# Queries and keys kept on chip by parity-masked key parts, and the experts' weights scaled on ScalarE

## The chip, the cores and the metric

The kernel runs on the 8 cores of one Trainium2 chip. Every core works on 4 of the 32 sequences and talks to no other core. The time is device microseconds of the slowest core, the median of several runs; lower is better.

## The reference, cut to what matters

The input x is (32, 128, 256), the context has the same shape. Four sublayers follow each other, all in fp32:

```
x = x + tanh(g_xattn[0]) * cross(layernorm(x), ctx)       # 16 heads of 16; q, k with bias; softmax(q k / 4) v, then Wo
x = x + tanh(g_ffn[0])   * ragged(layernorm(x))           # 8 heads of 32; a second layernorm; q, k, v with bias
x = x + tanh(g_xattn[1]) * layernorm(x) * decayed sums of ctx * ctx
x = x + tanh(g_ffn[1])   * relative_and_experts(layernorm(x))
   # 16 heads of 16, scores q k + q p[shift]; p = position table @ wp, shifted by i - j;
   # then a layernorm, a router (top 4 of 32 gates), and all 32 experts:
   # moe = sum over e of gate_e * relu(x2 @ keys_e) @ values_e,  keys_e 256 x 128, values_e 128 x 256
```

Products in plain fp16 would not be exact enough: a product of two fp32 numbers is made of fp16 parts, high*high + high*low + low*high, where low is what high leaves over.

## The kernel before, in words

A core has B = 4 sequences of S = 128 tokens, D = 256 features in KT = 2 halves of 128. The work is a list of 12 steps: (cross, b), (ragged, b), (relative, b) for b = 0 to 3. A step n has 4 units of 4 heads (2 units in the ragged layer). Its stages: `norm` (VectorE, with `rstd` on GpSimd), `input_T` (transposes on TensorE, copied by ScalarE), `qk` (`queries_keys`, line 708 by the helper `proj_T`), `high` and `low` (fp16 parts, ScalarE `high_parts` at lines 939 and 943, VectorE `low_parts` at lines 1130 and 1135), `v` and `copy_v`, and for each unit `scores` (lines 782, 786), `max` (lines 1164, 1167), `exp` (lines 963, 965), `transpose` (line 795), `copy_pT`, `values` (line 806); then `out` (line 821) and `update`.

Heads lie side by side on the partitions of a query or key tile, 16 or 32 rows each. To get four heads' scores separately the kernel does two different things. In the cross and ragged layers `mask_keys` (line 1152, VectorE) writes copies of the keys' two parts in which only one head's rows are not zero, and `scores` runs three 128-row products of 512 columns, four heads side by side in the columns. In the relative layer `store_parts` (lines 560 to 565) writes the parts to a scratch tensor in DRAM and `load_stack` (line 574) reads them back so that four terms of 16 rows stand above each other on 64 partitions: one 64-row product gives a head's whole score. `rel_products` (line 769) does the same against the position table, which makes the same trip once (`store_positions`, `load_positions`). The position products leave by ScalarE (`rel_copy`, line 954), go to a second scratch tensor and come back shifted (`store_rel`, `load_shifted`).

The experts' weights come in 16 chunks of 2 experts. A chunk has two parts, keys and values. Each is staged by SP's queue (lines 552, 553), multiplied by a power of two on GpSimd (`scale_chunk`, line 651), rounded to fp16 by ScalarE (`split_high`, line 999), and GpSimd writes what is left over (`split_low`, line 658). All this lies beside the attention layers. The experts run in two groups of two sequences, 16 pairs each: `hidden` (line 868), `hid_high` (line 1019), `hid_low` (line 1231), `outputs` (line 889), `added` (line 1244).

The order of each engine's work is written by a planner, `timetable()`: every stage has an engine, a cost in ns, inputs and banks that it takes and frees; the planner simulates, and picks by urgency (the longest way to the end, with an offset `HASTE` for each step). Weights have little urgency and fill gaps. The engines then run their lists in this order and wait on semaphores. PSUM: one bank for queries and keys, scores in two, position products in one (`REL_BANK`), so a position product waits for the copy of the last.

## Time and profile before

| | |
|---|---|
| median of 3 runs | 315.93 us (313.36 to 316.17) |
| profiled execution | 313.25 us |
| its span on the slowest core (7) | 311.5 us |
| spans of the cores | 303.6 to 311.5 us |
| TensorE busy | 248.2 us (80%), 1824 matmuls |
| VectorE busy | 230.8 us (74%) |
| ScalarE busy | 152.4 us (49%) |
| GpSimd busy | 108.1 us (35%) |
| moved by DMA | 33.18 MB, mean 107 GB/s |
| granted TensorE clock | 0.863 in the mean of the core |

The profile is of one execution. "Busy" counts an engine's instructions, not its waits for semaphores. The granted clock is what TensorE was allowed, as a share of 2.4 GHz; at 0.5 it runs at 1.2 GHz, and a mean between the two says how much of a stretch was spent at each. An fp32 matmul is recorded as two records.

### The profile page before, as it was taken

How to read it: one execution, taken by the hardware profiler on the slowest of the kernel's cores; microseconds unless marked ns; L12 is line 12 of the kernel's file. 1: busy time of each engine (PE TensorE's matmuls, PEld its weight loads, DVE VectorE, ACT ScalarE, POOL GpSimd, SP SyncE). 2: the span in 40 equal slices, each digit the busy share in tenths (PEclk: the TensorE clock that was granted, in tenths of full speed). 3: DMA queues.
4: the chain of work that ended last, by engine and by line, in shares of the span. 5: the costliest groups of instructions: out<-in, count | busy, mean ns of one | idle time of the engine just before them, and what ended most of it. 6: DMA issues, size and time to landing. Idle time of an engine off the chain costs nothing.

```text
span 311.5 us, 5888 instructions; the slowest of 8 cores (303.6 to 311.5 us)
## 1 busy us (share of the span) xinstructions
PE 248.2 (80%) x1824; PEld 180.1 (58%) x1824; DVE 230.8 (74%) x710; ACT 152.4 (49%) x543; POOL 108.1 (35%) x155
## 2 busy tenths in 40 slices
PE   0674699695795747957788957799999999999994
PEld 0663466364563425733536533467767877888883
DVE  1677949997899988474632677446879999988886
ACT  2226559587557365433576783742347613222220
POOL 3239502588677678765652042100000011000000
PEclk9988979999979955885756795559999999999999
DMA  4997000275622041486887866430054000100000
GB/s 139 261 345 238 3 0 2 64 141 113 158 67 69 22 115 39 114 254 201 227 231 209 249 179 192 137 102 0 2 170 137 3 2 0 35 0 3 2 0 34
DMA packets 42781, 33.18 MB, mean 107 GB/s; under 512 B 2432, under 2 KB 41600, under 8 KB 42624
## 3 DMA queue, kind: packets, MB, share of 16 engines
q1 hardware_dynamic: 42320, 32.74, 37.4%
q8 instruction: 15, 0.25, 0.3%
q10 hardware_dynamic: 432, 0.08, 0.1%
q14 instruction: 14, 0.11, 0.1%
HBM read 21.28 MB, written 11.53 MB: 105 GB/s over the span
## 4 chain that ended last, share of the span: by engine, by line
PE 43%; DVE 24%; DMA 11%; issue 9%; ACT 8%; SPq 2%; POOL 1%; DVEq 0%; ACTq 0%
PE bank L868 13%; PE bank L889 11%; PE bank L708 5%; DMA shape_constants<-in_fixed 4%; DVE qk_stack L1152 3%; DVE neg_max L1167 3%; PE bank L795 3%; PE bank L821 2%; DVE t L1244 2%; ACT probs L965 2%; PE bank L769 2%; DMA rel_scratch<-rel_rows 2%; DMA qk_stack<-qk_scratch 2%; ACT probs L963 2%; DMA rel_shifted<-rel_scratch 2%
## 5 line engine op out<-in xcount | busy, mean ns | idle before, releaser
L1244 DVE SCALAR_TENSOR_TENSOR t<-bank,gate,t 128x256 f32<-128x256 f32 x124 | 53.0, 476 | 5.5 <-PE bank L889 5.3
L889 PE MATMUL bank<-vals_hi,ctxT 128*128 128x256 f16 x256 | 49.7, 277 | 1.0 <-DVE t L1244 0.5
L1019 ACT ACTIVATE ctxT<-bank 128x512 f16<-128x512 f32 x32 | 19.1, 597 | 57.8 <-PE bank L889 36.4
L965 ACT ACTIVATE probs<-bank,neg_max 128x128 f32<-128x128 f32 x96 | 33.9, 368 | 23.4 <-DVE neg_max L1167 20.3
L628 POOL TENSOR_TENSOR var<-mean_var,eps 128x1 f32<-128x1 f32 x28 | 6.8, 241 | 97.9 <-DVE mean_var L1058 97.4
L889 PE MATMUL bank<-vals_lo,ctxT 128*128 128x256 f16 x128 | 35.4, 276 | 0.0
L795 PE MATMUL bank<-shape_constants,probs 128*128 128x128 f32 x160 | 29.7, 317 | 3.0 <-ACT probs L963 2.7
L954 ACT ACTIVATE rel_rows<-bank 128x512 f32<-128x512 f32 x32 | 18.9, 592 | 23.2 <-PE bank L769 22.4
L1231 DVE SCALAR_TENSOR_TENSOR ctxT<-bank,ctxT 128x512 f16<-128x512 f32 x32 | 21.9, 684 | 10.2 <-ACT ctxT L1019 10.1
L889 PEld LDWEIGHTS bank<-vals_hi,ctxT 128*128 128x128 f16 x256 | 25.5, 100 | 6.5 <-issue 2.4
L795 PEld LDWEIGHTS bank<-shape_constants,probs 128*128 128x128 f32 x160 | 22.3, 164 | 10.4 <-issue 4.0
L868 PE MATMUL bank<-x2T_hi,keys_hi 128*128 128x256 f16 x128 | 25.4, 281 | 1.1 <-DVE ctxT L1231 1.1
L868 PE MATMUL bank<-x2T_hi,keys_lo 128*128 128x256 f16 x128 | 25.4, 282 | 0.0
L868 PE MATMUL bank<-x2T_lo,keys_hi 128*128 128x256 f16 x128 | 25.4, 282 | 0.0
L963 ACT ACTIVATE probs<-rel_shifted,neg_max 128x128 f32<-128x128 f32 x64 | 24.8, 392 | 1.3 <-DVE neg_max L1164 0.7
L1164 DVE CUSTOM_DVE_ANT_0 rel_shifted<-bank,rel_shifted 128x128 f32<-128x128 f32 x64 | 14.7, 286 | 12.8 <-DMA rel_shifted<-rel_scratch 12.3
L769 PE MATMUL bank<-pos_stack,qk_stack 64*128 64x256 f16 x64 | 16.0, 342 | 9.3 <-ACT rel_rows L954 6.2
L1173 DVE COPY probsT<-bank 128x512 f32<-128x512 f32 x28 | 19.0, 684 | 5.1 <-PE bank L795 4.3
L1167 DVE TENSOR_REDUCE neg_max<-bank 128x4 f32<-128x512 f32 x24 | 16.2, 681 | 5.1 <-PE bank L786 5.0
L965 ACT ACTIVATION_READ_ACCUMULATOR probs<-bank,neg_max 128x1 f32 x96 | 19.8, 206 | 0.0
L806 PE MATMUL bank<-probsT,v 128*32 128x128 f32 x320 | 17.3, 310 | 1.2 <-DVE yT L1185 0.6
L658 POOL TENSOR_TENSOR vals_lo<-vals_staged,vals_hi 128x512 f16<-128x512 f32 x12 | 14.1, 1174 | 10.9 <-ACT vals_hi L999 10.9
(146 smaller groups left out, 545.4 us busy)
## 6 DMA issues: line engine op xcount, KB each, us to landing
rel_scratch<-rel_rows SPq DMA_DIRECT2D x16, 512.0 KB, 3.5
rel_shifted<-rel_scratch SPq DMA_DIRECT2D x16, 256.0 KB, 3.8
keys_staged<-in_keys SPq DMA_DIRECT2D x24, 128.0 KB, 4.2
vals_staged<-in_values SPq DMA_DIRECT2D x12, 256.0 KB, 4.8
qk_stack<-qk_scratch SPq DMA_DIRECT2D x4, 512.0 KB, 5.5
cross_weights<-in_cross_weights SPq DMA_DIRECT2D x2, 512.0 KB, 8.8
ragged_weights<-in_ragged_weights SPq DMA_DIRECT2D x1, 1024.0 KB, 14.4
relative_weights<-in_relative_weights SPq DMA_DIRECT2D x2, 512.0 KB, 9.1
```

The source lines that it names most:

```text
L769: ins = nc.tensor.matmul(bF[:, i * RELP:(i + 1) * RELP], stack[half(p), batch(n) % STACKS, 0, r, t, :], pos[half(p), r, t, :], start=True, ...
L795: ins = nc.tensor.transpose(banks[pT_bank(k)][:, i * S:(i + 1) * S], pr[:, k % 2, i, :], m["ident"])
L868: ins = nc.tensor.matmul(banks[hidden_bank(q)][:, j * width:(j + 1) * width], keys[kp][:, k, CHUNK * c + j, :], x2p[xp][:, k, group * widt ...
L889: ins = nc.tensor.matmul(banks[bank][:, t * D:(t + 1) * D], hT[q % 2][hp][:, j * width + t * P:j * width + (t + 1) * P], vals[vp][:, e, :] ...
L954: nc.scalar.activation(relrow[:, u % 2, 2 * i:2 * i + 2, :], bF[:].rearrange("p (h r) -> p h r", h=2), ACT.Copy).then_inc(rel_copied, 1)
L963: ins = nc.scalar.activation(pr[:, k % 2, i, :], bd[:, u, i], ACT.Exp, scale=-1.0, bias=nmax[:, k % 2, i:i + 1], accum_out=sums[:, b, h:h ...
L965: ins = nc.scalar.activation(pr[:, k % 2, i, :], banks[score_bank(k)][:, i * S:(i + 1) * S], ACT.Exp, bias=nmax[:, k % 2, i:i + 1], accum_ ...
L1019: nc.scalar.activation(hT[q % 2][0], banks[hidden_bank(q)][:], ACT.Relu).then_inc(h_hi, 1)
L1167: nc.vector.tensor_reduce(nmax[:, k % 2], banks[score_bank(k)][:].rearrange("p (h s) -> p h s", h=4), AX, ALU.max, negate=True).then_inc(m ...
L1173: nc.vector.tensor_copy(prT[:, k % 2], banks[pT_bank(k)][:].rearrange("p (h s) -> p h s", h=4)).then_inc(pT_copied_dve, 1)
L1231: nc.vector.scalar_tensor_tensor(hT[q % 2][1], banks[hidden_bank(q)][:], 0.0, hT[q % 2][0], ALU.max, ALU.subtract).then_inc(h_ready, 1)
L1244: nc.vector.scalar_tensor_tensor(acc[:, b], part, own, acc[:, b], ALU.mult, ALU.add).then_inc(y_added, 1)
```

## The change

**Keys and queries.** The relative layer's trip through DRAM and the masked copies of the other two layers both go. All layers now keep two tiles for each step, 4 steps deep (`SLOTS = 4`): `queries` with a high and a low part, and `own_keys` with a high and a low part, each in two copies: in one the rows of the heads of odd number are zero, in the other those of even number. ScalarE writes the two high copies in reading PSUM, with the parity mask as scale; VectorE writes the low ones with the mask as a factor. The position table is kept the same way. A product then takes the 32 partitions that hold two heads (64 in the ragged layer, whose heads have 32 rows) and gives both heads, side by side in the columns. Three passes make a score instead of one stacked product. A unit's heads now lie in one row group in both halves, so `members` changes, and `values` is done for two units at once in the cross and relative layers, with `probsT` 4 deep instead of 2.

**Bias.** Queries' and keys' bias was added in the fp16 parts. It now enters by products: the bias columns are transposed once on TensorE, cut into high and low parts, and each projection of 128 columns gets two products of 8 rows more.

**Scaling.** `scale_chunk` leaves GpSimd; ScalarE's `split_high` scales in place first, waits for itself, and then rounds.

The planner's costs of the changed stages change with them; `HASTE` and the offsets stay.

```
-            add("pool", "scale", c, i, 1120, [("stage", c, 0)])
-            add("act", "split_high", c, i, 530, [("scale", c, i)] + ...)
+            add("act", "split_high", c, i, 1060, [("stage", c, 0)])
...
-        for part in range((2, 1, 0)[layer]):
-            add("dve", "mask", n, part, 800, ...)
-        if rel:
-            add("sp", "store", n, 0, 1950, ...)
-            add("sp", "load", n, 0, 500, ...)
...
-                    add("pe", "rel", n, h, 220, [("load", n, 0), ("pos_load", 0, 0), ("rel_copy", *half)])
+                    add("pe", "rel", n, h, 650, [("low", n, 0), ("pos_low", 0, 0), ("rel_copy", *half)])
...
-            add("pe", "scores", n, u, 240 if rel else 700, ...)
+            add("pe", "scores", n, u, 650, [("low", n, 0)] + ...)
...
+            if layer == RAGGED or u % 2:
+                add("pe", "values", n, u, 450 if layer == RAGGED else 900, ...)
...
+                pool.wait_ge(ident_loaded, 16)
+                nc.gpsimd.tensor_copy(bias_rows[:], m["ident"][0:8, 0:8].unsqueeze(2).to_broadcast([8, 8, S])).then_inc(bias_rows_set, 1)
...
+                        for part in range(2):
+                            ins = nc.tensor.matmul(ps[:, t, :], bias_parts[:, part], bias_rows[:, 4 * kind(n) + 2 * i + t], start=False, stop=(part == 1))
...
+                terms = ((0, 0), (0, 1), (1, 0))
...
                 def rel_products(n, h):
-                    for i, (r, t, p, head) in enumerate(members(n, h // 2)[2 * (h % 2):2 * (h % 2) + 2]):
-                        ins = nc.tensor.matmul(bF[:, i * RELP:(i + 1) * RELP], stack[half(p), batch(n) % STACKS, 0, r, t, :], pos[half(p), r, t, :], start=True, stop=True)
+                    rows = rows_of_unit(n, u)
+                    for i, (part, pos_part) in enumerate(terms):
+                        ins = nc.tensor.matmul(bF[:].rearrange("p (q r) -> p q r", q=2), queries[rows, n % SLOTS, part, t, :], pos[rows, pos_part, :, t, :], start=(i == 0), stop=(i == 2))
...
                 def scores(n, u):
+                    for t in range(KT):
+                        for i, (part, key_part) in enumerate(terms):
+                            ins = nc.tensor.matmul(bank[:, 2 * t * S:2 * (t + 1) * S].rearrange("p (q s) -> p q s", q=2), queries[rows, n % SLOTS, part, t, :], own_keys[rows, n % SLOTS, key_part, :, t, :],
+                                                   start=(i == 0), stop=(i == 2))
...
                 def values(n, u):
-                    for i, (r, t, p, h) in enumerate(members(n, u)):
-                        ins = nc.tensor.matmul(psY[32 * r:32 * r + 32, t, :], v[...], prT[:, k % 2, i, :], ...)
+                    done = value_units(n, u)
+                    for i in range(4):
+                        for j in done:
+                            r, t, p, h = members(n, j)[i]
+                            ins = nc.tensor.matmul(psY[32 * r:32 * r + 32, t, :], v[...], prT[:, unit_index(n, j) % 4, i, :], ...)
...
                 def high_parts(n):
+                    for q in range(2):
+                        nc.scalar.activation(own_keys[:, n % SLOTS, 0, q], psK, ACT.Identity, scale=odd_even[kind(n)][:, q:q + 1])
+                    nc.scalar.activation(queries[:, n % SLOTS, 0], psQ, ACT.Copy).then_inc(qk_hi, 1)
...
                 def split_high(c, part):
+                    act.wait_ge(staged[i], 16 * (KT + 1) * (c // STAGES + 1))
+                    nc.scalar.activation(flat, flat, ACT.Copy, scale=VAL_SCALE if part else KEY_SCALE).then_inc(weights_scaled, 1)
                     act.wait_ge(weights_scaled, 2 * c + part + 1)
...
                 def low_parts(n):
+                    for q in range(2):
+                        nc.vector.scalar_tensor_tensor(own_keys[:, n % SLOTS, 1, q], psK, odd_even[kind(n)][:, q:q + 1], own_keys[:, n % SLOTS, 0, q], ALU.mult, ALU.subtract)
+                    nc.vector.tensor_tensor(queries[:, n % SLOTS, 1], psQ, queries[:, n % SLOTS, 0], ALU.subtract).then_inc(qk_split, 1)
-                def mask_keys(n, part):
```

## Rows read from the trace of the kernel before

**Rows 1.** Stretches: from:to, length, busy per engine, clock, DMA share, GB/s.

```profile
core 7: us, PE busy (x) PEld busy (x) DVE busy (x) ACT busy (x) POOL busy (x), PEclk, DMA share, GB/s
20.00:122.00 102.00, 73.67 (x508) 49.10 (x508) 89.23 (x223) 62.97 (x270) 65.25 (x90) 0.89 0.34 87
122.00:200.00 78.00, 59.59 (x349) 37.93 (x349) 41.80 (x182) 46.40 (x153) 35.94 (x46) 0.68 0.70 199
200.00:265.00 65.00, 63.29 (x545) 48.30 (x546) 51.60 (x170) 28.47 (x91) 1.77 (x4) 0.93 0.18 54
265.00:311.50 46.50, 42.00 (x383) 36.99 (x380) 39.37 (x97) 9.75 (x17) 0.00 (x0) 1.00 0.04 13
```

**Rows 2.** VectorE's groups, 20 to 122 us: shapes, count, busy us, mean ns, idle before.

```profile
L1152 DVE TENSOR_SCALAR qk_stack<-qk_parts,cross_masks 128x512 f16<-128x512 f16 x16 | 9.8, 673 | 0.0
L1135 DVE SCALAR_TENSOR_TENSOR qk_parts<-bank,cols,qk_parts 128x128 f16<-128x128 f32 x28 | 7.8, 341 | 1.7 <-ACT qk_parts L943 1.7
L1152 DVE TENSOR_SCALAR keys_hi<-qk_parts,ragged_masks 128x512 f16<-128x512 f16 x8 | 6.9, 917 | 0.1
L1152 DVE TENSOR_SCALAR rel_shifted<-qk_parts,cross_masks 128x512 f16<-128x512 f16 x8 | 4.2, 586 | 0.0
L1152 DVE TENSOR_SCALAR keys_lo<-qk_parts,ragged_masks 128x512 f16<-128x512 f16 x8 | 3.5, 498 | 0.0
```

**Rows 3.** Chain that ended last, 122 to 200 us: start, us, what.

```profile
126.74 0.77 DVE qk_parts L1130 x2
...
131.57 6.04 DMA qk_stack<-qk_scratch
```

**Rows 4.** Groups of the weights (20 to 122 us) and relative low parts (whole span).

```profile
L651 POOL TENSOR_TENSOR keys_staged<-keys_staged,key_scale 128x512 f32<-128x512 f32 x8 | 8.6, 1074 | 0.1
L999 ACT ACTIVATE keys_hi<-keys_staged 128x512 f16<-128x512 f32 x7 | 4.4, 629 | 0.0
...
L1130 DVE TENSOR_TENSOR qk_parts<-bank,qk_parts 128x256 f16<-128x256 f32 x8 | 3.0, 418 | 4.3 <-ACT qk_parts L939 4.3
```

**Rows 5.** Timeline of VectorE and GpSimd near 82 us: start, us, instruction.

```profile
81.60 1.17 POOL L658 TENSOR_TENSOR keys_lo<-keys_staged,keys_hi 128x512 f16<-128x512 f32 x1
81.66 1.25 DVE L1066 TENSOR_SCALAR t<-x_all,mean_var,rstd 128x256 f32<-128x256 f32 x1 [0.93 <-POOL rstd L630]
```

**Rows 6.** Timeline of TensorE at 2.4 GHz, and one piece of the chain (last).

```profile
22.65 1.06 PE L708 MATMUL bank<-xnT,cross_weights 128*128 128x128 f32 x8
...
31.99 0.81 PE L786 MATMUL bank<-qk_stack,qk_parts 128*128 128x512 f16 x3
...
46.20 0.64 PE L806 MATMUL bank<-probsT,v 128*32 128x128 f32 x16
...
151.40 0.39 PE L769 MATMUL bank<-pos_stack,qk_stack 64*128 64x256 f16 x2
...
271.10 1.31 PE bank L868 x12
```

**Rows 7.** Stretches of lines 769, 782 and 806 alone, in this order.

```profile
122.00:200.00 78.00, 13.09 (x50) 3.04 (x50) 0.68 0.70 199
200.00:311.50 111.50, 2.94 (x14) 0.79 (x14) 0.96 0.12 37
...
122.00:200.00 78.00, 4.64 (x40) 3.25 (x40) 0.68 0.70 199
200.00:311.50 111.50, 2.60 (x24) 1.62 (x24) 0.96 0.12 37
...
20.00:122.00 102.00, 8.10 (x160) 3.73 (x160) 0.89 0.34 87
122.00:200.00 78.00, 6.04 (x96) 2.46 (x96) 0.68 0.70 199
200.00:311.50 111.50, 3.20 (x64) 1.32 (x64) 0.96 0.12 37
```

**Rows 8.** Timeline of VectorE: the first maximum of scores.

```profile
24.07 0.68 DVE L1167 TENSOR_REDUCE neg_max<-bank 128x4 f32<-128x512 f32 x1
```

More of the change, by code:

```diff
@@ L130 @@
 EXPERTS = ("hidden", "hid_high", "hid_low", "outputs", "added")
[L131 removed]
+WEIGHTS = ("stage", "split_high", "split_low", "fetch", "scale_wq")
 STAGE_HASTE = dict.fromkeys(WEIGHTS, -60000)
@@ L241, in timetable @@
             user = last_in_bank(score_bank, k)
-            operands = ("load", n, 0) if rel else ("mask", n, u % 2 if layer == CROSS else 0)
-            add("pe", "scores", n, u, 240 if rel else 700, [operands] + ([("max" if kind(unit(user)[0]) == RELATIVE else "exp", *unit(user))] if user >= 0 else []))
+            add("pe", "scores", n, u, 650, [("low", n, 0)] + ([("max" if kind(unit(user)[0]) == RELATIVE else "exp", *unit(user))] if user >= 0 else []))
             add("dve", "max", n, u, 1150 if rel else 600, [("scores", n, u), ("rel_load", n, u)] + ([("exp", *unit(k - 2))] if k >= 2 else []))
@@ L589, in load_shifted @@
                     sp.dma_start(bd[:, u], src).then_inc(rel_loaded[u], 16)
[L591 to L603 removed]
+                stage = dict(rel_store=store_rel, rel_load=load_shifted, fetch=lambda part, u: fetch(part), stage=lambda c, u: stage_weights(c))
                 for name, n, u in order["sp"]:
@@ L709, in proj_T, with bias_T, proj_biased @@
                     return ins
+                def bias_T():
+                    pe.wait_ge(bq_scaled, 2)
+                    pe.wait_ge(ident_loaded, 16)
+                    nc.tensor.transpose(bQK[0:8, 0:P], m["cols"][:, 0:4, :].rearrange("p i t -> p (i t)"), m["ident"]).then_inc(bias_T_done, 1)
+                def proj_biased(n, i, ps, w, src):
+                    if kind(n) == RELATIVE:
+                        return proj_T(ps, w, src)
+                    for t in range(KT):
+                        for k in range(KT):
+                            nc.tensor.matmul(ps[:, t, :], w[:, k, t * P:(t + 1) * P], src[:, k, :], start=(k == 0), stop=False)
+                        for part in range(2):
+                            ins = nc.tensor.matmul(ps[:, t, :], bias_parts[:, part], bias_rows[:, 4 * kind(n) + 2 * i + t], start=False, stop=(part == 1))
+                    return ins
                 def queries_keys(n):
@@ L778, in scores @@
                         wait(pe, probs_ready, user + 1)
-                    if kind(n) == RELATIVE:
-                        pe.wait_ge(stack_loaded[b % STACKS], 16 * (b // STACKS + 1))
-                        for i, (r, t, p, h) in enumerate(members(n, u)):
-                            ins = nc.tensor.matmul(bank[:, i * S:(i + 1) * S], stack[half(p), b % STACKS, 0, r, t, :], stack[half(p), b % STACKS, 1, r, t, :], start=True, stop=True)
-                    else:
-                        pe.wait_ge(keys_masked, masked_count(n, u))
-                        for i, (q, own) in enumerate(terms(n, u)):
-                            ins = nc.tensor.matmul(bank[:], q, own, start=(i == 0), stop=(i == 2))
+                    if u == 0:
+                        pe.wait_ge(qk_split, n + 1)
+                    rows = rows_of_unit(n, u)
+                    for t in range(KT):
+                        for i, (part, key_part) in enumerate(terms):
+                            ins = nc.tensor.matmul(bank[:, 2 * t * S:2 * (t + 1) * S].rearrange("p (q s) -> p q s", q=2), queries[rows, n % SLOTS, part, t, :], own_keys[rows, n % SLOTS, key_part, :, t, :],
+                                                   start=(i == 0), stop=(i == 2))
                     ins.then_inc(scores_done, 1)
@@ L1208, in position_low @@
                     dve.wait_ge(pos_hi, 1)
-                    nc.vector.tensor_tensor(pos_parts[:, 1], banks[REL_BANK][:], pos_parts[:, 0], ALU.subtract).then_inc(pos_split, 1)
+                    for q in range(2):
+                        hi, lo = (pos[:, part, q].rearrange("p t c -> p (t c)") for part in range(2))
+                        ins = nc.vector.scalar_tensor_tensor(lo, banks[REL_BANK][:], odd_even[RELATIVE][:, q:q + 1], hi, ALU.mult, ALU.subtract)
+                    ins.then_inc(pos_split, 1)
                 def input_low(b):
```

212 lines of the change are left out of this document (68 added, 144 removed).

## The prediction

> **What bounds the kernel now.** I read first the table by stretches [rows 1], whose cuts are at 20 us (the input loads are in), 122 us (the first projection of a relative layer), 200 us (the first expert) and 265 us (only experts are left). The question is which engine is full where. From 20 to 122 us it is VectorE: 89.2 of 102 us, with TensorE at 73.7, ScalarE at 63.0 and GpSimd at 65.3. From 122 to 200 us none is full: TensorE is busy 59.6 of 78 us, but at a mean granted clock of 0.68, so for much of the time at 1.2 GHz of its 2.4. From 200 us on TensorE is busy 105.3 of 111.5 us, at a clock of 0.93 and 1.00: the experts' products are the bound.
>
> The groups of VectorE in the first of these stretches [rows 2] show what the change takes there: four groups of line 1152, the masked copies of the keys, hold 9.8 + 6.9 + 4.2 + 3.5 = 24.4 us of the 89.2. The chain of waits around the first relative layer [rows 3] shows the other piece: its query and key parts are finished at 127.5 us, and the copy of them that comes back from the scratch tensor lands at 137.6 us. That is 10.1 us of pure transfer for the first batch; later ones lie beside other work.
>
> **The edits, first stretch (20 to 122 us).** VectorE loses the 24.4 us of masks. The low parts were four instructions of 0.341 us [rows 2], 1.36 us a step; they become three, of 256 elements out of PSUM each. The nearest row is the relative layer's low part, the same size and sources, at 0.418 us [rows 4]: 1.25 us, so nothing lost. A second gain is indirect. A 128x256 tensor_scalar of VectorE took 1.25 us while it began inside a GpSimd tensor_tensor of 1.17 us and ended with it [rows 5]; a mask of 512 elements shows means from 0.498 to 0.917 us [rows 2] for one operation. GpSimd loses the scalings of 1.07 us [rows 4], about half of what it collides with. The one shown pays some 0.8 us over the 0.418 us of a neighbour of its size [rows 4]; for a dozen like it I take 0.25 us each, 3 us, between nothing and that. VectorE: 89.2 - 24.4 - 3 = 62 us.
>
> ScalarE takes the scalings. Line 999, the same 512 elements, costs 0.629 us [rows 4] and 18 of these fall here: + 11 us, 74 us of load. GpSimd falls to about 44 us. ScalarE is now the engine that waits for each staged chunk, and exponentials are queued behind; in the trace GpSimd stood idle 0.1 us ahead of a group of eight scalings [rows 4], so the chunks had landed. I cost it at nothing; without that cover each late chunk puts its landing time on ScalarE.
>
> TensorE takes more. Scores of the cross and ragged layers were three products of 512 columns and are six of 256: twelve products of 256 columns take 1.31 us in the full stage [rows 6], 0.109 each, so six are 0.655 us either way. The values products change their order: four heads in four different column groups became two groups in turn. Sixteen records took 0.64 us [rows 6], where eight projection records of the same 128 columns took 1.06 us, 2.1 for sixteen: they overlapped 3.3 ways. Two ways gives 1.07 us, + 0.43 for each pair of units. 160 records, ten pairs, lie here [rows 7]: + 4.3 us. The bias enters by 8 short products a step; some 7 steps at half of 0.109 us each are + 3 us. TensorE: 73.7 + 7.3 = 81 us, now the fullest engine. Upper bound of the gain: 102 - 81 = 21 us, if it ran without a gap; lower bound: nothing. The densest stage we see, before 265 us, keeps TensorE at 63.3 of 65 us; this one has layer norms and softmax between, so I take 0.91: 81 / 0.91 = 89 us. **Gain 13 us.**
>
> The start is no term. The bias transpose, its two parts and GpSimd's bias rows come ahead of the first projection (some 2 us, by four small operations), GpSimd's bias rows also ahead of the first rstd; but the first maximum runs at 24.07 us [rows 8], behind masks that go and behind the constants for which VectorE waits. What is late is covered by that.
>
> **122 to 200 us.** The round trip of 10.1 us goes, with 12 stores, 4 loads and three position transfers of SP's queue, in which the relative rows' stores and loads stand behind. Against it, each half-unit of position products was two products of 256 columns (the terms stacked on 64 rows) and becomes three of 512: 0.218 us against 0.655, + 0.437. A relative score unit was four of 128 and becomes six of 256: + 0.437 too. In this stretch there are 50 / 2 = 25 half-units and 40 / 4 = 10 score units, and 96 / 8 = 12 units of values [rows 7]: 35 x 0.437 + 6 x 0.43 = 17.9 us at 2.4 GHz. The present work at full rate is 59.6 x 0.68 = 40.5 us; together 58.4. The clock decides. The stretch before, where TensorE is busy 72% against 76% here, is granted 0.89: the share alone does not set it, the gaps do, and longer products leave fewer of them. I take that 0.89: 58.4 / 0.89 = 65.6 us. Its gaps are transfers of relative rows that stay; at 89% full it lasts 74 us. **Gain 4 us.** Bounds: 10 us gained if the round trip goes and the rest hides; at the present 0.68 it is 58.4 / 0.68 / 0.91 = 94 us, 16 us lost.
>
> **From 200 us.** 14 / 2 + 24 / 4 = 13 pieces of 0.437 and 64 / 16 = 4 pairs of 0.43 [rows 7] land in a stage where TensorE is full: 7.4 us, nothing hides them. **Loss 7 us**; 0 if they all come to lie before 200 us, 14 if twice as many are left.
>
> Sum: -13 - 4 + 7 = -10 us. The profiled execution took 313.25 us (span 311.5 us); forecast 303 us. The median of the runs is 315.93 us, 2.7 above the profiled one, so 303 is 4.1% under it.
>
> **A rule that speaks against it.** A product of three times 512 columns on 128 rows, after other work, took 0.81 us against 0.655 by the dense rate, so 0.155 us is fill; two of 256 columns on 64 rows took 0.39 against 0.218, 0.17 of fill [rows 6]. A change of row grouping thus shows no price of its own. The Trainium skill, TensorEngine Tiling, "Key Properties", says that a change of tiling mode drains the engine. This trace does not show it; what it would do is the second rival below.
>
> **Rivals.**
> - *The low clock stays* (12%), the slower side. Place: the relative stage, 122 to 200 us; mechanism: the position products wait for ScalarE's copies and for each other's bank, TensorE stays at 1.2 GHz, and three-pass products cost double. For it: clock 0.68 now; against: more columns in the same gaps. 313.25 - 13 + 16 + 7 = 323 us. It decides once this stage lasts over 84 us, that is 58.4 / (84 x 0.91) = a clock under 0.76.
> - *The first stage does not shrink* (15%). Units of 32 or 64 rows stand between 128-row work in all 24 cross and ragged units, 48 changes of grouping where there was none; a fill of 0.17 us at each is 8 us more TensorE, 89 / 0.91 = 98 us. By the skill's rule named above this is what happens. ScalarE at 74 us with waits for chunks would do the same. Gain 4 instead of 13: 312 us.
> - *All of the cover holds* (12%): gains 18 and 10, loss 4: 289 us. For it: the 81 us of TensorE in the first stretch are at a mean clock of 0.89 and shrink if it rises, so 84 us would hold them.
> - *The change moves nothing that matters* (6%): stalls move to the rows' scratch transfers, on which VectorE waits already: 315 us.
>
> The forecast has 55%, its own range 295 to 310 us. For 8 in 10: 291 to 317 us. A change under 1% of the median (312.8 to 319.1 us) is not to be told from none. The second rival lies on that border: faster 0.73, same 0.14, slower 0.13.
>
> **What would show it.** Line 1152 gone and VectorE under 70 us before the first relative projection, which starts near 109 us; position products about 2 us after the relative low parts instead of 10; a granted clock over 0.85 in that stage; experts begin near 184 us and take 116 us to the end; sixteen values records in some 1.07 us. Wrong, if TensorE is under 80% full with ScalarE waiting for staged chunks, or if the relative stage is longer than 84 us.

## The result and the profile after

The changed kernel takes 339.1 and 339.7 us, against a median of 314.8 us for the kernel before: a ratio of 1.080 (1.071 to 1.089, the 95% interval; so with every ratio below). Some executions of every kernel are a few per cent slower on one half of the chip, as two more of the changed kernel were (355.2 and 363.9 us), and no ratio here counts them. The forecast was 303 us, 0.96. The sign is wrong. The profiled execution took 339.14 us (span 337.3 us on core 7), 25.9 us above that of before.

The table by stretches of the slowest core, cut at 75 us, at the first relative projection and at the first expert (columns: stretch, length, busy us and instructions of TensorE, its weight loads, VectorE, ScalarE, GpSimd, then granted clock, DMA share, GB/s):

```profile
20.00:75.00 55.00, 54.08 (x238) 36.11 (x239) 19.50 (x44) 24.54 (x114) 9.30 (x14) 1.00 0.18 51
75.00:128.00 53.00, 46.42 (x372) 34.15 (x370) 39.32 (x113) 40.98 (x145) 26.67 (x44) 0.97 0.22 58
128.00:208.00 80.00, 67.75 (x378) 42.83 (x379) 47.65 (x185) 59.29 (x180) 32.48 (x45) 0.71 0.43 128
208.00:337.30 129.30, 124.09 (x1009) 94.81 (x1007) 95.60 (x290) 47.29 (x129) 1.77 (x4) 0.96 0.19 54
```

Beside [rows 1]: VectorE has fallen from 89.2 to 58.8 us before the first relative layer, as wanted, but TensorE, forecast at 81 us there, is busy for 100.5. From 20 to 75 us it is busy for 54.08 of 55 us and does only 238 matmuls, where the next 53 us hold 372. The list of VectorE's waits says whom it waits for (us in total, times, longest); 31.0 of the 31.1 us lie from 20 to 128 us:

```profile
DVE neg_max L1115 <- PE bank L749: 31.1, 13, 6.5
```

The timeline of TensorE tells why (start, us, line, operation, tiles, rows and columns, count). The same six score products of a cross unit, and the same projection with its bias products, in core 7 early and late:

```profile
15.91 1.22 PE L681 MATMUL bank<-xnT,cross_weights 128*128 128x128 f32 x4
17.06 0.39 PE L683 MATMUL bank<-bias_rows,bias_parts 8*128 8x128 f16 x2
...
37.18 1.46 PE L749 MATMUL bank<-masked_keys,query_parts 32*128 32x256 f16 x6
38.57 1.11 PE L759 MATMUL bank<-shape_constants,probs 128*128 128x128 f32 x4
...
58.15 1.46 PE L749 MATMUL bank<-masked_keys,query_parts 32*128 32x256 f16 x6
59.54 1.11 PE L759 MATMUL bank<-shape_constants,probs 128*128 128x128 f32 x4
...
80.87 0.82 PE L749 MATMUL bank<-masked_keys,query_parts 32*128 32x256 f16 x6 [0.80 <-ACT probs L926]
...
103.11 0.71 PE L681 MATMUL bank<-xnT,ragged_weights 128*128 128x128 f32 x4
103.76 0.28 PE L683 MATMUL bank<-bias_rows,bias_parts 8*128 8x128 f16 x2
```

1.46 us against 0.82, 1.22 against 0.71: until some 75 us TensorE runs at 1.2 GHz. The column of the granted clock says 1.00 there; its first recorded change in this core is at 74.1 us, and ahead of that it can't be trusted, so the durations decide. In core 2 the same products are already fast here:

```profile
61.34 0.82 PE L749 MATMUL bank<-masked_keys,query_parts 32*128 32x256 f16 x6
```

Five cores (1 to 5) become fast at 47 to 52 us and end at 324 to 332 us; cores 0, 6 and 7 at 73 to 76 us and end at 332 to 337 us. In the kernel before, the fast durations begin at 12 to 24 us, with relapses of 3 to 10 us until 28 to 44 us.

Where the 25.8 us of span went, by the two landmarks of the forecast, the first relative projection and the first expert (us; the slowest core of each profiled execution; the other kernels are the experiments below; the forecast's 118 is by its sum, its last paragraph has 116):

| kernel | first relative projection | first expert | span | relative stage | from first expert |
|---|---|---|---|---|---|
| before | 122.2 | 200.4 | 311.5 | 78.2 | 111.1 |
| forecast | 109 | 184 | 301 | 74 | 118 |
| after | 128.2 | 208.6 | 337.3 | 80.4 | 128.7 |
| e2, no bias | 107.7 | 188.5 | 320.1 | 80.8 | 131.6 |
| e1, 128 rows | 109.1 | 185.3 | 307.3 | 76.2 | 122.0 |
| e6, 128 rows ahead only | 109.4 | 197.5 | 323.2 | 88.1 | 125.7 |
| e10, 64 rows | 129.6 | 201.7 | 327.8 | 72.1 | 126.1 |
| e14, bias on 128 rows | 104.4 | 191.6 | 317.3 | 87.2 | 125.7 |
| e15, both, heads apart | 109.1 | 182.8 | 302.5 | 73.7 | 119.7 |
| e5, 128 rows, no bias | 98.3 | 176.5 | 298.1 | 78.2 | 121.6 |
| e12, e5 with scaling on GpSimd | 99.3 | 171.1 | 295.2 | 71.8 | 124.1 |
| e3, before with scaling moved | 119.6 | 189.0 | 301.1 | 69.4 | 112.1 |

Of the 36 us between forecast and result, 19 lie ahead of the first relative projection, 6 in the relative stage and 11 behind the first expert.

### The profile page after: what moved, and what is told of

Same layout as the page of the kernel before. It is cut to its first block, busy times and chain, and to the rows that moved or that the text cites. A ratio compares the mean times of both kernels' runs of the same rounds, so it can differ in the third digit from the quotient of the medians.

```text
span 337.3 us, 6156 instructions; the slowest of 8 cores (324.1 to 337.3 us)
## 1 busy us (share of the span) xinstructions
PE 300.6 (89%) x2025; PEld 213.0 (63%) x2025; DVE 208.8 (62%) x662; ACT 175.8 (52%) x573; POOL 76.4 (23%) x122
## 4 chain that ended last, share of the span: by engine, by line
PE 72%; DVE 10%; ACT 9%; issue 5%; DMA 2%; POOL 1%; ACTq 0%; DVEq 0%
PE bank L835 12%; PE bank L856 11%; PE bank L681 8%; PE bank L749 8%; PE bank L759 6%; PE bank L734 6%; PE bank L773 5%; PE bank L666 4%; PE bank L712 3%; PE bank L788 3%; PE bank L683 2%; DMA gates<-in_gates 2%; ACT probs L924 2%; DVE t L1195 2%; ACT rel_rows L915 1%
## 5 line engine op out<-in xcount | busy, mean ns | idle before, releaser
L749 PE MATMUL bank<-masked_keys,query_parts 32*128 32x256 f16 (+1 forms) x240 | 41.5, 330 | 0.8 <-ACT probs L926 0.8
L1115 DVE TENSOR_REDUCE neg_max<-bank 128x4 f32<-128x512 f32 x24 | 16.3, 687 | 31.3 <-PE bank L749 31.1
L759 PE MATMUL bank<-shape_constants,probs 128*128 128x128 f32 x160 | 31.8, 337 | 2.5 <-ACT probs L924 2.4
L734 PE MATMUL bank<-pos_parts,query_parts 32*128 32x512 f16 x96 | 30.9, 433 | 3.1 <-DVE query_parts L1101 1.9
L749 PEld LDWEIGHTS bank<-masked_keys,query_parts 32*128 32x128 f16 (+1 forms) x240 | 22.5, 110 | 14.7 <-issue 7.6
L904 ACT ACTIVATE masked_keys<-bank,parity_of 128x256 f16<-128x256 f32 x24 | 10.1, 471 | 32.2 <-PE bank L683 26.6
L773 PE MATMUL bank<-probsT,v 128*32 128x128 f32 x320 | 24.4, 310 | 1.2 <-DVE probsT L1121 1.1
```

The source lines that it names most:

```text
L734: ins = nc.tensor.matmul(bF[:].rearrange("p (q r) -> p q r", q=2), queries[rows, n % SLOTS, part, t, :], pos[rows, pos_part, :, t, :], sta ...
L749: ins = nc.tensor.matmul(bank[:, 2 * t * S:2 * (t + 1) * S].rearrange("p (q s) -> p q s", q=2), queries[rows, n % SLOTS, part, t, :], own_ ...
L759: ins = nc.tensor.transpose(banks[pT_bank(k)][:, i * S:(i + 1) * S], pr[:, k % 2, i, :], m["ident"])
L773: ins = nc.tensor.matmul(psY[32 * r:32 * r + 32, t, :], v[:, b, p, t * P + 32 * r:t * P + 32 * r + 32], prT[:, unit_index(n, j) % 4, i, :] ...
```

## The experiments

Of the kernels below e1, e2, e5, e6, e8, e9, e10 and e12 leave something out (the separation of the heads, the bias, two passes), so their times show a cause and are not to be had; e3, e4, e7, e11, e13, e14, e15 and e16 compute the whole result.

The theory (A): products that fill few of the array's 128 rows (32 or 64 in positions and scores, 8 in the biases) keep TensorE at 1.2 GHz. Its rivals: the volume of the new work, the bias products by their number, the scaling on ScalarE, a cold start that only lasts.

**e1: all 128 rows.** Position and score products of the changed kernel over all partitions, so that heads run together; same products, same columns.

```diff
-                    rows = rows_of_unit(n, u)
+                    rows = slice(0, P)
```

(twice, in the position products and in the scores)

> The changed kernel with the score and position products on all 128 partitions instead of 32 (64 in the ragged layer): the same number of products, the same columns, the same order; left out is the separation of the heads, since every row now enters. Theory A (the rows): products that fill a quarter of the array's rows keep TensorE at 1.2 GHz in the first stretch, which the trace of the changed kernel shows in the weight loads' durations (0.18 us a 128x128 fp32 load of a transpose until 50 to 75 us, 0.10 us after). Then here the fast loads begin near 20 us, as before the change, and the 54 us that TensorE works between 20 and 75 us shrink by some 20 us: about 319 us. Theory B (the volume): TensorE is simply given more work and more changes of order; rows do not matter to the clock. Then the time stays within 1% of the changed kernel's 339 us.

Measured: 310.2 us, ratio 0.989 (0.978 to 1.000): 29 us came back by filling rows, 9 more than A had, and B is out. The lasting fast durations begin at 26 to 37 us, not near 20. Its stretches:

```profile
20.00:109.10 89.10, 80.53 (x609) 61.48 (x609) 58.42 (x155) 65.41 (x259) 35.90 (x57) 0.98 0.26 75
109.10:185.30 76.20, 56.88 (x380) 39.10 (x380) 48.28 (x191) 58.93 (x179) 32.52 (x45) 0.88 0.50 134
185.30:307.30 122.00, 116.65 (x1008) 97.28 (x1006) 95.29 (x285) 46.94 (x129) 1.77 (x4) 0.99 0.19 57
```

The first row has the forecast's own totals: TensorE 80.5 us (forecast 81) in 89.1 us (forecast 89). The total held for a kernel with full rows, but in part by chance: the bias is dearer than forecast (below), and the clock is above 0.89. It isn't 0.98 either: its first recorded change is at 30.4 us, and with the 10 us ahead of that taken at 1.2 GHz the mean is 0.92.

**e2: no bias products.** The changed kernel, the biases of queries and keys left out (`proj_T` in every layer).

> The changed kernel without the 64 short products that add the bias (the bias is left out of queries and keys; its transpose and its two parts are still made and waited for). Theory A (cost of a switch): the trace shows 3.31 us for a step's projections at the high clock and 5.9 at the low one, against 2.1 and 3.7 us before the change; 4 steps at each give 4 x 1.2 + 4 x 2.2 = 14 us of TensorE, nearly all of it on the path in the first 120 us: about 327 us. Theory B (the low rows of these products also hold the clock down): a further 10 to 20 us, the fast weight loads begin near 20 us: under 318 us. Theory C: hidden; within 1% of 339 us.

Measured: 319.0 and 321.9 us, 1.021 (1.008 to 1.034): 17 to 20 us, for 64 products, between A and B. The lasting fast durations begin at 23 to 28 us on six cores and at 44 us on two; one of these two sets the time.

**e3: the scaling alone.** The kernel before, with the experts' weights scaled on ScalarE as in the change.

```diff
-WEIGHTS = ("stage", "scale", "split_high", "split_low", "fetch", "scale_wq")
+WEIGHTS = ("stage", "split_high", "split_low", "fetch", "scale_wq")
+                    act.wait_ge(staged[i], 16 * (KT + 1) * (c // STAGES + 1))
+                    flat = vst[i].rearrange("p c d -> p (c d)") if part else kst[i].rearrange("p k c h -> p (k c h)")
+                    nc.scalar.activation(flat, flat, ACT.Copy, scale=VAL_SCALE if part else KEY_SCALE).then_inc(weights_scaled, 1)
```

> The kernel before with only the scaling moved to ScalarE. Theory A: VectorE's operations beside GpSimd's lose half of their stalls and the stretch to 122 us is VectorE's, so 3 to 6 us are gained: 308 to 312 us. Theory B: ScalarE waits for staged chunks with exponentials behind it, and this is part of the loss of the changed kernel: 3 us or more slower than the kernel before. Theory C: neither, within 1%.

Measured: 302.5 us, 0.965 (0.956 to 0.974), well under A's range. It beats both kernels. VectorE's busy time falls from 230.8 to 224.2 us in the span, 4.9 us of it ahead of the first relative projection, which comes 2.6 us earlier; of its groups from 20 to 119.6 us, one of ragged masks stands at 430 ns where [rows 2] had 917, the cross masks at 709 where it had 673:

```profile
L1154 DVE TENSOR_SCALAR qk_stack<-qk_parts,cross_masks 128x512 f16<-128x512 f16 x16 | 10.4, 709 | 0.0
L1154 DVE TENSOR_SCALAR keys_hi<-qk_parts,ragged_masks 128x512 f16<-128x512 f16 x8 | 2.9, 430 | 0.1
```

So shorter operations of VectorE beside GpSimd can be one part of it; that GpSimd held them up is argued and not shown. Most of the gain, 8.8 us, lies in the relative stage, where TensorE is busy for 53.5 us at a granted clock of 0.75 instead of 60.0 at 0.67. Why the clock rose there was not followed further.

**e4: the scaling put back** on GpSimd in the changed kernel.

> The changed kernel with the scaling back on GpSimd, all else as changed. Theory A (the scaling is no part of the loss): since VectorE is only 62% busy there, within 1% of 339 us either way. Theory B (ScalarE's second pass over each chunk delays exponentials): 5 us or more faster than 339 us.

Measured: 337.1 and 337.4 us, 1.075 (1.063 to 1.087), the changed kernel's time within the intervals. The scaling has no part in the loss, and while TensorE is the bound it gives nothing either.

**e5: 128 rows and no bias products.**

> The changed kernel with score and position products on all 128 partitions (heads not separated) and without the 64 bias products (bias left out): the edits of e1 and e2 together. e1 took 30 us off the changed kernel and e2 16 us. Theory A: both act on the low clock of the first stretch, so together they give less than the sum: what is left of the bias at the high clock is 1.2 us for each of 8 steps, 10 us: about 300 us. Theory B: they are independent: 340 - 30 - 16 = 294 us.

Measured: 299.7 us, 0.954 (0.949 to 0.958), as A had it: 39 us under the changed kernel, less than the sum of e1 and e2.

**e6: 128 rows ahead of the relative layers only.**

> As e1, but only the scores of the cross and ragged layers take all 128 partitions; the relative layer keeps its 32-row products. It tells in which stretch the 30 us of e1 lie. Theory A: the first stretch holds the loss (54 us of TensorE at 1.2 GHz until about 75 us): 318 to 322 us, the relative stage as in the changed kernel. Theory B: the relative stage, whose granted clock was 0.71, holds most: 330 us or more.

Measured: 324.8 us, 1.033 (1.028 to 1.038), between the two ranges. About 15 of e1's 29 us come from the cross and ragged scores, the rest from the relative ones: the relative stage stays long, at 88.1 us against 76.2.

**e7: a warm start.** Sixteen products of 128 columns on all 128 rows, whose results nobody reads, behind the first transposes.

> The changed kernel with 16 products of the identity with itself (fp32, 128 rows, into a bank not yet in use) right behind the first transposes, where TensorE stands idle until 11 us. Theory A (what counts is what is running): the clock may rise, but it falls back once the 32-row work has begun, so the time stays within 2% of 340 us. Theory B (only the start matters: once granted, the clock is held by the thin products too): the fast loads begin near 12 us and stay, as they stay after 75 us in the changed kernel, about 318 us.

Measured: 337.3 us, 1.077 (1.069 to 1.084), as A had it. The extra products did bring the clock up, at 8 to 12 us; it fell again at 19 to 22 us and came back at 46 to 50 us on six cores and at 73 and 74 us on two, as in the changed kernel. Core 7, whose granted clock is on record from 11.4 us on (columns as above):

```profile
12.00:21.00 9.00, 6.35 (x46) 4.54 (x44) 5.26 (x25) 2.04 (x6) 2.38 (x6) 1.00 0.94 260
22.00:45.00 23.00, 22.13 (x94) 14.31 (x93) 7.67 (x16) 9.33 (x41) 7.38 (x10) 0.50 0.40 128
```

TensorE is busy for 22.13 of 23 us there, and granted 0.50. The start isn't the cause; what runs afterwards is.

**e8: one pass instead of three** in the relative positions and scores (two of the three partial products left out).

> The changed kernel with one pass (high times high) instead of three in the relative layer's position products and scores; the other two passes are left out. It takes away 64 products of 512 columns and 64 of 256, 49152 columns, 20.5 us at 2.4 GHz and 41 at 1.2. Theory A: the relative stage and the tail are TensorE's, so 17 to 28 us go: 312 to 323 us. Theory B: the relative stage is held by the transfers of the shifted rows and ScalarE; only what lies behind the first expert counts, under 12 us: 328 us or more.

Measured: 323.8 and 324.0 us, 1.031 (1.026 to 1.036), 1 us above A's range: fewer such products help, by 15 us, where filling them (with those of the other layers) gives 29.

**e9: the converse.** The kernel before, its cross and ragged scores on the first 32 partitions.

```diff
-                        yield parts[:, n % SLOTS, 0, i, cols], own
+                        yield parts[0:32, n % SLOTS, 0, i, cols], own
```

> The kernel before, with the score products of the 20 cross and ragged units given 32 of the 128 partitions, as many products of as many columns as before (most of a head's dimensions drop out of its sums). VectorE still builds its masks and the relative stage is as before. Theory A (products that fill 32 of the 128 rows keep TensorE at 1.2 GHz, whatever else the program does): TensorE's weight loads of 0.10 us begin later than in the kernel before (where they begin at 16 to 22 us), at 25 us or later, and the time grows by 3 to 12 us: a ratio of 1.01 to 1.04; less than the 15 us that the rows of these products cost in the changed kernel, as a stretch in which VectorE and TensorE take turns hides some. Theory B (the rows matter only in the changed kernel, by some other part of it, as the bias or the resident keys): a ratio within 0.99 to 1.01 and loads of 0.10 us from 16 to 22 us.

Measured: 318.8 us, 1.017 (1.008 to 1.026). The same edit does harm where nothing else of the change is present, though less than in the changed kernel. TensorE's granted clock from 20 to 120 us is 0.80 to 0.86 on seven of the eight cores, against 0.89 to 0.92 on all in the kernel before; on the slowest core, to the first relative projection, it is 0.77 instead of 0.89:

```profile
20.00:130.00 110.00, 88.40 (x513) 53.24 (x511) 89.98 (x227) 63.93 (x273) 65.38 (x90) 0.77 0.30 92
```

**e10: 64 rows** instead of 32.

> The changed kernel with the position products and the scores of the cross and relative units on 64 partitions instead of 32 (two heads' dimensions meet in a sum); ragged units stay at 64 as they were. Counts and columns are unchanged. Theory A (the filled rows decide, by degrees): the time lies between the 339 us of the changed kernel and the 310 us of 128 partitions, 317 to 330 us, and TensorE's weight loads of 0.10 us begin between 30 and 50 us. Theory B (it is the change of row group from product to product that costs, not the rows filled; two groups change as four do): within 3 us of the changed kernel.

Measured: 329.6 and 333.5 us, 1.059 (1.045 to 1.073). By the ratios that is 6 us under the changed kernel, where full rows give 29, and the intervals overlap. But the two halves differ. Up to the first relative projection nothing is gained, 129.6 us against 128.2. The relative stage is shorter; on the slowest core it is as short as with full rows, at a granted clock of 0.88 instead of 0.71:

```profile
129.60:201.70 72.10, 56.82 (x379) 37.10 (x379) 47.81 (x191) 58.47 (x179) 32.75 (x45) 0.88 0.48 140
```

Over the eight cores the stage takes 78 to 89 us at a clock of 0.62 to 0.78 with 32 rows (the changed kernel), 72 to 79 us at 0.78 to 0.88 with 64, and 73 to 76 us at 0.86 to 0.90 with 128 (e1). So there the clock rises with the rows. Ahead of that stage, beside bias products on 8 rows, 64 rows change nothing.

**e11 and e13: masked queries.** Full rows with the heads apart: the queries are copied for each unit, with the other units' rows at zero; ScalarE and VectorE write these copies, and two steps' parts are kept instead of four. The two labels are the same kernel.

```diff
-                    nc.scalar.activation(queries[:, n % SLOTS, 0], psQ, ACT.Copy).then_inc(qk_hi, 1)
+                    unit_mask = halves if kind(n) == RAGGED else quarters
+                    for u in range(units(n)):
+                        ins = nc.scalar.activation(queries[:, n % SLOTS, 0, u], psQ, ACT.Identity, scale=unit_mask[:, u:u + 1])
+                    ins.then_inc(qk_hi, 1)
```

> The changed kernel with every position and score product on all 128 partitions and the heads still kept apart: the queries are copied once for each unit (four copies, two in a ragged layer) with the rows of the other units at zero, the high parts by ScalarE (3 or 1 more activations a layer) and the low parts by VectorE (as many more), two layers' parts on chip instead of four. Three quarters of the rows now carry zeros. Theory A (rows filled, whatever they hold): near the 310 us of the run with unmasked queries, plus the extra passes of ScalarE and VectorE where they are not hidden, 310 to 322 us. Theory B (rows of zeros do no work and leave the clock low): 330 to 345 us, with TensorE's weight loads at 0.18 us until 45 us or later.

> The kernel with the queries masked for each unit and 128-row products once more, to give its ratio to the kernel before an interval: 309 to 313 us, a ratio of 0.985 to 1.00, if rows of zeros count as filled rows; above 1.03 if they do not.

Measured: 309.0 and 311.3 us in the first; in the second 310.3 us, 0.990 (0.985 to 0.994). Three rows in four carry zeros (half of them in the ragged layer), and the granted clock of the relative stage is as high as in e1 (0.89 to 0.93 over the cores of e13, against 0.86 to 0.90): that most rows hold zeros doesn't keep the clock down.

**e12: without rows, biases and scaling.** e5 with the scaling back on GpSimd, that is, the resident queries and keys by themselves.

> The changed kernel with all position and score products on 128 partitions, without the bias products (the queries' bias is left out) and with the experts' scaling back on GpSimd: what is left of the change are the resident queries and keys at a full array. The same with the scaling on ScalarE took 299.7 us, a ratio of 0.954; the kernel before with the scaling alone moved took 302.5 us, a ratio of 0.965. Theory A (the two parts overlap: with fewer VectorE operations on the path, GpSimd's hold on VectorE costs little, as putting the scaling back in the whole changed kernel cost 0.7 us): 299 to 304 us, a ratio of 0.95 to 0.97. Theory B (the scaling's 11 us is inside the 13 us that the run had gained, and the resident parts give next to nothing): 308 to 313 us, a ratio of 0.98 to 1.00.

Measured: 297.1 us, 0.944 (0.940 to 0.948), better than either range and than e5. The resident parts are worth up to 17 us by themselves, with heads mixed and no bias: 22.9 us up to the first relative projection, 6.4 in the relative stage, and 13.0 lost from the first expert on, where the forecast had 13, 4 and 7.

**e14: the bias products filled up.** The changed kernel, only the two bias tiles from 8 partitions to 128, 120 of them zeros.

```diff
-        bias_parts, bias_rows = sb("bias_parts", [8, 2, P], F16), sb("bias_rows", [8, 8, S], F16)
+        bias_parts, bias_rows = sb("bias_parts", [P, 2, P], F16), sb("bias_rows", [P, 8, S], F16)
-                nc.gpsimd.tensor_copy(bias_rows[:], m["ident"][0:8, 0:8].unsqueeze(2).to_broadcast([8, 8, S])).then_inc(bias_rows_set, 1)
+                nc.gpsimd.memset(bias_parts[:], 0.0).then_inc(bias_rows_set, 1)
+                nc.gpsimd.tensor_copy(bias_rows[:], m["ident"][:, 0:8].unsqueeze(2).to_broadcast([P, 8, S])).then_inc(bias_rows_set, 1)
```

> The changed kernel with its bias products filled to 128 rows: the tiles of bias parts and of selecting rows get 120 more partitions of zeros, the 64 products keep their columns. Nothing else changes, the position and score products stay on 32 and 64 rows. Theory A (the bias products cost through their 8 rows, by a switch of the array's form or by the clock): most of the 16 us that leaving them out saved comes, 323 to 331 us, a ratio of 1.03 to 1.055, and a projection step at the high clock takes 2.9 to 3.1 us instead of 3.31. Theory B (64 more products cost what they cost): within 3 us of the changed kernel's 339 us.

Measured: 318.8 us, 1.017 (1.014 to 1.021), under A's range: 20 us for zeros. Leaving the products out gave no more (e2, 1.021), within the intervals. All of it is gained ahead of the relative layers, 104.4 us against 128.2; the relative stage, with its 32-row products, stays long at 87.2 us. The timeline of TensorE shows a projection step (start, us, line, shapes):

```profile
45.60 0.66 PE L682 MATMUL bank<-ctxT,cross_weights 128*128 128x128 f32 x4
46.10 0.28 PE L684 MATMUL bank<-bias_rows,bias_parts 128*128 128x128 f16 x2
46.21 0.66 PE L682 MATMUL bank<-xnT,cross_weights 128*128 128x128 f32 x4
```

From one group of four to the next it is 0.61 us; in the changed kernel, as fast, it is 0.86 (102.26, 103.11, 103.97). With 8 rows each of these rounds has two changes of the array's form: 0.24 us for the two, 0.12 in the mean, 1.0 us for a step of four rounds, 8 us for the 8 steps at this clock. On the scores the same, in e14 (32 rows) and in e1 (128), unit by unit:

```profile
42.45 0.82 PE L750 MATMUL bank<-masked_keys,query_parts 32*128 32x256 f16 x6
43.20 0.66 PE L760 MATMUL bank<-shape_constants,probs 128*128 128x128 f32 x4
43.79 0.82 PE L750 MATMUL bank<-masked_keys,query_parts 32*128 32x256 f16 x6
```

```profile
33.05 0.83 PE L749 MATMUL bank<-masked_keys,query_parts 128*128 128x256 f16 x6
33.72 0.60 PE L759 MATMUL bank<-shape_constants,probs 128*128 128x128 f32 x4
34.16 0.82 PE L749 MATMUL bank<-masked_keys,query_parts 128*128 128x256 f16 x6
```

1.34 us against 1.10 or 1.11: 0.23 to 0.24 us for two changes, 0.12 in the mean again. The first product behind a change starts 0.09 to 0.10 us later than without one, to either side. Little of it shows in the durations: the group of 128-row products takes 0.05 to 0.06 us more (0.66 against 0.60, 0.71 against 0.66), the one of 32 rows nothing.

**e15 and e16: both filled, heads apart,** with the scaling on ScalarE and on GpSimd.

> Masked queries and bias products both on 128 rows: no product of the attention's scores, positions or biases uses fewer rows than the array has, and the heads are kept apart by zeros. The kernel with masked queries alone took 310.3 us, a ratio of 0.990. Theory A (8-row products cost by their rows): 300 to 306 us, a ratio of 0.955 to 0.975. Theory B (the products themselves cost): 308 to 312 us, 0.98 to 0.995.

> The same with the experts' scaling back on GpSimd. In the kernel without bias products and with unmasked queries this made 0.954 into 0.944; ScalarE has more to do here (the queries' masked copies). Theory A (with resident parts VectorE has slack and ScalarE is the scarcer of the two): 2 to 6 us below the run with the scaling on ScalarE. Theory B (GpSimd's hold on VectorE costs here as in the kernel before, where moving the scaling gained 11 us): 5 us or more above it.

Measured: 304.7 us, 0.973 (0.969 to 0.978), inside A's range; and 307.4 us, 0.979 (0.974 to 0.985), 2.8 us above, between the two ranges, with intervals that overlap: here the scaling's place can't be told. e15 is the change with zeros in place of partial rows, 34 us faster than it; e3, the small edit, is 2 us ahead by the medians, which its interval doesn't tell from e15's.

## Why the prediction was wrong

**The step that failed** is the clock in "TensorE: 73.7 + 7.3 = 81 us" and "81 / 0.91 = 89 us": the sum carried the first stretch's granted clock of 0.89 over to the changed kernel. The load was right in total, if not in each term. 54.08 us at 1.2 GHz are 27.0 us of work at the full clock, 46.42 us at 0.97 are 45.0, together 72; the forecast's 81 us at 0.89 are 72 as well. The same work took 100.5 us, since 1.2 GHz lasted to 75 us in the core that sets the end. In the relative stage "I take that 0.89" failed too: it is 0.71 there, hardly above the 0.68 of [rows 1]. The forecast had looked for the low clock in the relative stage alone (the first rival, 12%), and that stage lasts 80.4 us, under the 84 at which the rival decides. That the new products could take the clock down in the first stretch was not asked. The Trainium skill, TensorE: Matmul & The Clock Gate, "Part 1: The HAM clock gate", says that activity releases the throttle. Here an engine busy for 98% of the stretch was not released, and with the score products or the bias products on full rows it was (e1, e14): the busy share of a profile didn't foretell the clock.

**A second step** failed with it, the end of "A rule that speaks against it": "A change of row grouping thus shows no price of its own". It was read from the fill inside a run of like products, 0.155 against 0.17 us, and the price lies between the groups, 0.12 us a change. The change brings it about in the biases (8 for each of 8 steps, 64 x 0.12 = 8 us) and around the 24 cross and ragged units (at most 24 x 0.23 = 5.5 us); score products of two units that follow each other overlap and give some of it back (last section). The trace of the kernel before had such a price, for groups of columns instead of rows: four transposes and then scores on the whole array, and four transposes and then values on 32 columns each,

```profile
64.86 0.60 PE L795 MATMUL bank<-shape_constants,probs 128*128 128x128 f32 x4
65.30 0.81 PE L786 MATMUL bank<-qk_stack,qk_parts 128*128 128x512 f16 x3
...
72.47 0.60 PE L795 MATMUL bank<-shape_constants,probs 128*128 128x128 f32 x4
73.00 0.65 PE L806 MATMUL bank<-probsT,v 128*32 128x128 f32 x16
```

0.44 us from start to start against 0.53. The Trainium skill, TensorEngine Tiling (Array Packing), "Key Properties", which the forecast set aside, says that changing the tiling mode drains the engine; these gaps of 0.09 us and more agree with it.

Step by step:
- **VectorE, right.** 58.8 us before the first relative layer (forecast 62), no masks. It wasn't the bound once TensorE was: it waited 31.1 us for score products. ScalarE had 65.5 us there instead of the 74 forecast: 12 scalings fell in the stretch, not 18.
- **TensorE 81 us in the first stretch, wrong as it stands:** 100.5. With full rows 80.5 (e1). The bias term, 3 us for "some 7 steps at half of 0.109 us each", was mis-sized: from its first start to its last end a step's projections take 1.4 us more at the high clock (3.38 us against 1.95 in the kernel before) and 2.3 us more at the low one (5.93 against 3.61), 11 to 18 us for the 8 steps. From e1 to e5 it is 10.5 us. What e2 and e14 gave beyond that is put down to the clock: ahead of the first relative projection e14 has TensorE busy for 74.4 us instead of 100.5.
- **The values products, right:** 0.43 us for each pair; sixteen records take 1.07 us, as forecast:

```profile
81.99 1.07 PE L773 MATMUL bank<-probsT,v 128*32 128x128 f32 x16
```

- **The round trip, right:** the first relative low part ends at 134.4 us and its position products start at 134.6. The 4 us of gain are not there in the changed kernel (80.4 against 78.2 us); in e1 2 us are, at a clock of 0.88 (forecast 0.89). That the stage was missed by only 6 us is luck: TensorE did 48 us of work at the full clock in it (67.75 x 0.71), where the forecast had 58.4, as more of the work came after the first expert.
- **From the first expert, mis-sized:** forecast +7, measured +17.6. In e1, with as many late pieces, it is +10.9, so 6.7 are rows and clock. The rest is that the number of late pieces was taken from the kernel before. After (TensorE's groups from 208.6 us):

```profile
L734 PE MATMUL bank<-pos_parts,query_parts 32*128 32x512 f16 x46 | 13.5, 399 | 0.0
L749 PE MATMUL bank<-masked_keys,query_parts 32*128 32x256 f16 x48 | 7.2, 287 | 0.0
L712 PE MATMUL bank<-relative_weights,xnT 128*128 128x256 f32 x8 | 2.2, 392 | 0.0
L666 PE MATMUL bank<-xnT,relative_weights 128*128 128x128 f32 x16 | 2.1, 281 | 0.0
```

  46 / 3 + 48 / 6 = 23 pieces instead of 13, and the projections of a layer, of which [rows 7] and its stretch had none. The forecast's own bound, 14, stood for this case.
- **The scaling, mis-sized.** ScalarE's waits for chunks were costed at nothing, which held, and VectorE's stalls at 3 us. Alone it gave 11 us (e3). Behind resident parts it gives nothing that can be told (e4, e16) or takes some (e12 against e5, 0.944 against 0.954). A gain of one part was hidden by the loss of another.
- **The second rival** (15%, 48 changes at 0.17 us) had the price of a change, a little too dear (0.17 against 0.12 us), and missed the 64 changes of the biases and the clock; its 312 us were wrong too, by 27 us instead of 36. The first had the right sign.

**What the parts add to.** With full rows and no bias products the change gives 14 to 17 us (e5, e12); with both filled and the heads apart 9 us (e15); as written it loses 25. Rows (29 us) and biases (17 to 20 us) overlap: either mended alone brings the lasting fast durations forward from 47 to 76 us to 18 to 37 us (e1, e14), and in e2 to 23 to 28 us on six cores of eight. In the relative stage, where there are no bias products, only the rows of positions and scores count: on the slowest cores 88.1 and 87.2 us with 32 (e6, e14), 72 to 78 us with 64 or 128 (e10, e1, e15, e5).

**What stays open.** Whether the clock follows the rows addressed or the changes of form: filling all rows takes away both, and e9 brings in both. e10 doubles the rows and keeps the changes; its relative stage speaks for the rows, its first stretch, unchanged, doesn't. 64 rows without bias products were not run, nor 32-row products that follow each other without full ones between. Why three cores stay slow for 25 us more than the other five isn't known, nor why the scaling's move gains most in the relative stage of the kernel before.

## What to carry to other kernels

In this kernel products over few partitions between full ones were dearer than the same over all 128. Padding them with zeros cost the same columns and took away both the change of form and the low clock (e13, e14, e15), so it is the first thing to try. Before a sum is made from durations at the high clock, compare one kind of instruction early and late in the trace, and ask of every new form of product what stands next to it. And try each part of a change by itself: the small part here, one operation moved off GpSimd, was worth 11 us and was buried.

## What the runs showed of the hardware

- A change of the array between 8 or 32 rows and 128 costs 0.12 us in the mean of both ways at 2.4 GHz (0.24 us a round in e14 against the changed kernel, 0.23 to 0.24 in e1 against e14), seen between the starts of the groups. In the kernel before, a change from the whole array to groups of 32 columns costs 0.09 us (0.53 against 0.44).
- TensorE was busy 54.08 of 55 us and stayed at 1.2 GHz with 8-, 32- and 128-row products in turn; with scores and positions on all rows, up to three quarters of them zeros, it was at 2.4 GHz from about 30 us (e11, e13). Once up, the clock fell back under such a mix: e7 was granted 1.00 at 12 to 21 us and 0.50 at 22 to 45 us, 96% busy.
- The granted clock reads 1.00 up to its first recorded change, over durations of 1.2 GHz (1.46 us against 0.82 for the same six products).
- The changed kernel's cores differ by up to 29 us in when they become fast, on the same program, and by 13 us in their spans.
- Products on different row groups, one straight behind another, overlap (in e14 one unit's products start 8 to 19 ns behind the other's): twelve score products of two cross units took 1.06 us on 32 rows each (e14) and 1.47 us on all 128 (e15), both at 2.4 GHz. The forecast had "0.655 either way" for six.

```profile
23.73 1.06 PE L750 MATMUL bank<-masked_keys,query_parts 32*128 32x256 f16 x12
```

```profile
33.63 1.47 PE L750 MATMUL bank<-masked_keys,query_parts 128*128 128x256 f16 x12
```
